# Theta and phi projected in four TensorE passes instead of six, with the high and low parts summed after PSUM

**Profile.** How to read it: one execution, slowest core, us unless ns; L and a number is a source line. 1 busy time by engine, 2 the same in 40 slices (tenths; PEclk the granted TensorE clock), 3 DMA queues, 4 the chain that set the end, 5 groups by cost and what they waited for, 6 DMA issues and landing times. The chain is left out here.

```text
span 2570.0 us, 36882 instructions
## 1 busy us (share of the span) xinstructions
PE 2502.9 (97%) x11256; PEld 1890.6 (74%) x11256; DVE 1954.7 (76%) x2612; ACT 1712.9 (67%) x2974; POOL 1376.4 (54%) x1163
## 2 busy tenths in 40 slices
PE   6999999999999999999999999999999998999998
PEld 4777777777777777777777777777777776888887
DVE  6778787878787878787878787878777874666665
ACT  5677776776767676767777676767676761555555
POOL 4666566666666666666666666666565551111111
PEclk8999999999999999999999999999999999999999
DMA  3344444454545454545444444444544444999995
GB/s 128 100 133 124 131 126 132 133 132 130 135 111 143 114 142 120 141 124 139 126 127 133 124 129 128 127 138 116 149 116 124 105 127 165 328 357 355 355 356 209
DMA packets 191932, 406.84 MB, mean 158 GB/s; under 512 B 89232, under 2 KB 93456, under 8 KB 191760
## 3 DMA queue, kind: packets, MB, share of 16 engines
q1 hardware_dynamic: 155040, 271.07, 33.3%
q0 software_dynamic: 36720, 133.71, 20.4%
HBM read 201.66 MB, written 134.22 MB: 131 GB/s over the span
## 5 line engine op out<-in xcount | busy, mean ns | idle before, releaser
L842 ACT ACTIVATE e_val<-ps_st 128x512 f32<-128x512 f32 x1024 | 594.4, 596 | 370.0 <-PE ps_st L715 368.4
L834 ACT ACTIVATE dump<-ps_scores,neg_max 128x1024 bf16<-128x1024 f32 x503 | 560.0, 1113 | 242.4 <-DVE neg_max L950 239.9
L950 DVE TENSOR_REDUCE neg_max<-ps_scores 128x1 fp32r<-128x1024 f32 x503 | 613.6, 1220 | 101.6 <-PE ps_scores L678 99.5
L1091 POOL TENSOR_TENSOR e_lo<-e_val,e_hi 128x512 fp32r<-128x512 f32 x256 | 329.9, 1289 | 394.7 <-ACT e_hi L851 249.3
L744 PE MATMUL ps_oy<-e_val,g_val 128*128 128x512 f32 x1024 | 524.2, 593 | 0.0
L715 PE MATMUL ps_st<-theta,phi 97*128 97x512 f32 x1024 | 470.7, 460 | 10.5 <-PEq L233 5.7
L1086 POOL CAST e_hi<-e_val 128x512 fp32r<-128x512 f32 x384 | 263.3, 686 | 241.0 <-ACT e_val L842 131.5
L678 PE MATMUL ps_scores<-phi,theta 96*128 96x512 f32 x1006 | 379.5, 458 | 11.7 <-DVE g_pool L918 11.7
L1103 POOL TENSOR_TENSOR y_split<-y_val,y_split 128x1024 fp32r<-128x1024 f32 x127 | 310.9, 2448 | 91.0 <-DVE y_split L1005 91.0
L1073 POOL TENSOR_TENSOR x_lo<-x_raw,x_hi 128x1024 fp32r<-128x1024 f32 x118 | 295.2, 2501 | 61.7 <-ACT x_hi L809 61.7
L678 PEld LDWEIGHTS ps_scores<-phi,theta 96*128 96x128 f32 x1006 | 186.0, 190 | 148.9 <-issue 122.8
(11 more groups left out here) (228 smaller groups left out, 4826.8 us busy)
## 6 DMA issues: line engine op xcount, KB each, us to landing
x_nat<-in_xN SPq DMA_DIRECT2D x128, 512.0 KB, 5.1
y_sum<-y_val POOLq DMA_DIRECT2D x127, 512.0 KB, 5.5
y_spill<-y_val SPq DMA_DIRECT2D x127, 512.0 KB, 3.3
x_raw<-in_xT SPq DMA_DIRECT2D x122, 512.0 KB, 5.6
theta<-y_spill SPq DMA_DIRECT2D x64, 512.0 KB, 6.3
y_split<-y_spill SPq DMA_DIRECT2D x64, 512.0 KB, 6.4
out<-y_val POOLq DMA_DIRECT2D x64, 512.0 KB, 6.1
out<-x_nat POOLq DMA_DIRECT2D x64, 512.0 KB, 6.0
```

The lines of the kernel that those rows point to most:

```text
L834: act.activation(dump[:, k % 2, :], half_of("chunk", k), ACT.Exp, bias=neg_max[:, t % TURNS, j:j + 1].bitcast(F32), accum_out=total[:, t % ...
L842: act.activation(e_val[:, q % RING, :], ps_st[:, q % 2, :], ACT.Exp).then_inc(s_e, 1)
L950: dve.tensor_reduce(neg_max[:, t % TURNS, j:j + 1], half_of("chunk", k), AX.X, ALU.max, negate=True).then_inc(s_max, 1)
L1091: pool.tensor_tensor(e_lo[:, splits(q) % SPLIT_RING, :], e_val[:, q % RING, :], e_hi[:, splits(q) % SPLIT_RING, :].bitcast(F32), ALU.subtr ...
```

**Timings so far.**

- median of 3 runs: 2572.21 us (2570.41 to 2573.1)
- profiled execution: 2571.67 us
- its span: 2570.0 us
- mean granted TensorE clock: 0.994
- TensorE busy: 2502.9 us (97%)
- TensorE weight loads: 1890.6 us (74%)
- VectorE busy: 1954.7 us (76%)
- ScalarE busy: 1712.9 us (67%)
- GpSimd busy: 1376.4 us (54%)

**Computes.**

```python
theta = einsum('bhwc,cd->bhwd', x, w_theta).reshape(B, H * W, -1)          # 4096 x 32
phi = maxpool2x2(einsum('bhwc,cd->bhwd', x, w_phi)).reshape(B, M, -1)      # 1024 x 32
attn = softmax(einsum('bnd,bmd->bnm', theta, phi), axis=-1)                # 4096 x 1024
g = maxpool2x2(einsum('bhwc,cd->bhwd', x, w_g)).reshape(B, M, -1)          # 1024 x 128
attn_g = einsum('bnm,bmd->bnd', attn, g).reshape(B, H, W, -1)
x = sigma * einsum('bhwd,dc->bhwc', attn_g, w_out) + x
# layer 1
f = x_flat - mean(x_flat)                        # 256 x 65536
ff = (1 - EPS) * f @ f.T / (n - 1) + EPS * eye
L = cholesky(ff); out = (inv(L) @ f) * gamma + beta
```

**Modification.** The weights of theta and phi lie side by side with their own rests in one 128-column operand (theta hi, phi hi, theta lo, phi lo: 4 times 32 columns). One pass per channel half over x hi gives both products, and one more per half over x lo uses the first 64 columns: four passes in place of six. PSUM then holds hi parts in partitions 0 to 63 and rests in 64 to 127. ScalarE rounds theta from the PSUM partitions 0 to 31 and copies the rests to SBUF (`rest_tp`, new); VectorE adds the two halves (`sum_tp`, new), and pools phi and takes theta's rest from the sum. The third copy of theta's hi part, which ScalarE's wider write gave before, is made by a DMA (`third_theta`, new). The opening, whose projections keep six passes, holds its weights in `e_hi` and packs `w_tp` for the stream. The projection of g follows in the same step instead of the next. The step tables move, the split blocks are 0, 2, 4, 5 instead of 1, 4, 6, 7; ScalarE rounds two blocks of a tile (one before), VectorE takes the rest of one (two before), GpSimd rounds two (three before) and takes the rests of three (two before).

```diff
...
     CHUNK_STEPS = range(0, STEPS, STEPS // CHUNKS)
-    PROJ_STEPS = (1, 7, 11, 17, 21, 27, 31, 37)
+    PROJ_STEPS = (1, 5, 11, 17, 21, 25, 33, 37)
     MOMENT_STEPS = (15, 29, 43, 59)
     TURN_STEP = 51
-    XHI_STEPS = (4, 10, 13, 19, 28, 29, 34, 42)
-    PHI_STEPS = (6, 12, 18, 19, 24, 33, 40, 42)
-    SPLIT = (1, 4, 6, 7)
-    REST_ON_VECTOR = (1, 4)
-    HALF_ON_SCALAR = (6,)
+    XHI_STEPS = (3, 11, 16, 19, 28, 32, 34, 42)
+    STACK_STEPS = (10, 13, 19, 21, 27, 28, 36, 40)
+    SPLIT = (0, 2, 4, 5)
+    REST_ON_VECTOR = (4,)
+    HALF_ON_SCALAR = (4, 5)
     Y_RING = 4
...
-        w_tp_hi = sb("w_tp_hi", [P, CC, P], F32R)
-        w_tp_lo = sb("w_tp_lo", [P, CC, P], F32R)
+        w_tp = sb("w_tp", [P, CC, P], F32R)
...
+        tp_val = sb("tp_val", [P, 2, NT])
...
-        s_phi2 = [sem("s_phi2_0"), sem("s_phi2_1")]
+        s_tprest = sem("s_tprest")
+        s_sum = sem("s_sum")
+        s_copied = [sem("s_copied0"), sem("s_copied1")]
...
+        o_packed = sem("o_packed")
...
-        w3_hi, w3_lo = w_tp_hi[:, :, :], w_tp_lo[:, :, :]
+        w3_hi = e_hi[:, 0, :].rearrange("p (a d) -> p a d", d=P)[:, 0:CC, :]
+        w3_lo = e_hi[:, 1, :].rearrange("p (a d) -> p a d", d=P)[:, 0:CC, :]
         first_pool = e_val[0:DA, 0:2, :].rearrange("p r n -> p (r n)")
...
                                               ).then_inc(o_wo, 1)
+                        if k == 3:
+                            for n, raw in enumerate((w_t, w_p)):
+                                dve.tensor_copy(w_tp[:, :, n * DA:(n + 1) * DA], raw[:, :, :]).then_inc(o_packed, 1)
+                            for n, raw in enumerate((w_t, w_p)):
+                                dve.wait_ge(o_packed, n + 1)
+                                dve.tensor_tensor(w_tp[:, :, (n + 2) * DA:(n + 3) * DA], raw[:, :, :],
+                                                  w_tp[:, :, n * DA:(n + 1) * DA].bitcast(F32), ALU.subtract
+                                                  ).then_inc(o_packed, 1)
                         if k == TILES - 2:
...
                         sp.dma_start(phi[DA:2 * DA, buf, cols].bitcast(F32),
-                                     phi[0:DA, buf, cols].bitcast(F32)).then_inc(s_phi2[buf], 16)
+                                     phi[0:DA, buf, cols].bitcast(F32)).then_inc(s_copied[buf], 16)
+
+                    def third_theta(k):
+                        buf, place = which(k)
+                        cols = slice(place * NT, (place + 1) * NT)
+                        sp.wait_ge(s_th_hi, k + 1)
+                        sp.dma_start(theta[2 * DA:3 * DA, buf, cols].bitcast(F32),
+                                     theta[0:DA, buf, cols].bitcast(F32)).then_inc(s_copied[buf], 16)
...
                         t, b = divmod(q, MB)
-                        if b == 7 and t + 2 < rows:
+                        if b == 6 and t + 2 < rows:
                             turn_max(t + 2)
-                        k = projected(q, XHI_STEPS, 4)
+                        k = projected(q, XHI_STEPS, 2)
                         if k is not None and k + 4 < loads:
                             load_xt(k + 4)
-                        k = projected(q, PHI_STEPS, 3)
+                        k = projected(q, STACK_STEPS, 2)
                         if k is not None:
+                            third_theta(k)
                             second_phi(k)
-                        if b == 7 and t >= 1:
+                        if b == 6 and t >= 1:
                             store_y(t - 1)
...
                         elif kind == "project":
-                            pe.wait_ge(s_th_lo, k + 1)
+                            pe.wait_ge(s_th_hi, k + 1)
+                            pe.wait_ge(s_sum, k + 1)
                             pe.wait_ge(s_gpool, k + 1)
...
                             pe.wait_ge(s_xhi, k - 1)
-                        for cc in range(CC):
-                            pe.matmul(acc, w_tp_hi[:, cc, :], x_hi[:, slot, cc, :], start=(cc == 0), stop=False)
-                            pe.matmul(acc, w_tp_lo[:, cc, :], x_hi[:, slot, cc, :], start=False, stop=False)
+                        pe.matmul(acc, w_tp[:, 0, :], x_hi[:, slot, 0, :], start=True, stop=False)
                         if k >= 2:
...
                         for cc in range(CC):
-                            last = pe.matmul(acc, w_tp_hi[:, cc, :], x_lo[:, slot, cc, :],
-                                             start=False, stop=(cc == CC - 1))
+                            pe.matmul(acc[0:2 * DA, :], w_tp[:, cc, 0:2 * DA], x_lo[:, slot, cc, :],
+                                      start=False, stop=False)
+                        last = pe.matmul(acc, w_tp[:, 1, :], x_hi[:, slot, 1, :], start=False, stop=True)
                         last.then_inc(s_tp, 1)
...
                             done = TILES * image
-                            pe.wait_ge(s_phi2[image % 2], 16 * TILES * ((image + 1) // 2))
+                            pe.wait_ge(s_copied[image % 2], 32 * TILES * ((image + 1) // 2))
                             pe.wait_ge(s_philo, done)
...
                         attend(q)
-                        if due(q - 1, "project") is not None:
-                            item_rest(at_step[q - 1][0])
                         if q in at_step and q > 0:
                             item(at_step[q][0])
+                            if at_step[q][1] == "project":
+                                item_rest(at_step[q][0])
                             if at_step[q][1] == "moments":
...
+                    def rest_tp(k):
+                        act.wait_ge(s_tp, k + 1)
+                        if k >= 2:
+                            act.wait_ge(s_sum, k - 1)
+                        act.copy(tp_val[2 * DA:, k % 2, :], half_of("project", k)[2 * DA:, 0:NT]).then_inc(s_tprest, 1)
+
                     def theta_hi(k):
...
                         act.wait_ge(s_tp, k + 1)
-                        act.copy(theta[0:SHIFT, buf, place * NT:(place + 1) * NT],
-                                 half_of("project", k)[0:SHIFT, 0:NT]).then_inc(s_th_hi, 1)
+                        act.copy(theta[0:DA, buf, place * NT:(place + 1) * NT],
+                                 half_of("project", k)[0:DA, 0:NT]).then_inc(s_th_hi, 1)
...
                             theta_hi(k)
+                            rest_tp(k)
                         k = due(q - 1, "turn_g")
...
                             round_e(q + SPLIT_AHEAD)
-                        k = projected(q, PHI_STEPS)
+                        k = projected(q, STACK_STEPS)
                         if k is not None:
...
+                    def sum_tp(k):
+                        dve.wait_ge(s_tprest, k + 1)
+                        if k >= 2:
+                            dve.wait_ge(s_phipool, k - 1)
+                            dve.wait_ge(s_th_lo, k - 1)
+                        dve.tensor_tensor(tp_val[0:2 * DA, k % 2, :], half_of("project", k)[0:2 * DA, 0:NT],
+                                          tp_val[2 * DA:, k % 2, :], ALU.add).then_inc(s_sum, 1)
+
                     def pool_phi(k):
-                        dve.wait_ge(s_tp, k + 1)
+                        dve.wait_ge(s_sum, k + 1)
                         if k >= 2:
...
                         dve.tensor_reduce(pooled(phi_pool[:, k % 2, :]),
-                                          window(half_of("project", k)[SHIFT:, 0:NT]),
+                                          window(tp_val[DA:2 * DA, k % 2, :]),
                                           AX.XY, ALU.max).then_inc(s_phipool, 1)
...
                         dve.wait_ge(s_th_hi, k + 1)
-                        dst = theta[DA:2 * DA, buf, place * NT:(place + 1) * NT]
-                        dve.tensor_tensor(dst, half_of("project", k)[DA:2 * DA, 0:NT],
-                                          dst.bitcast(F32), ALU.subtract).then_inc(s_th_lo, 1)
+                        cols = slice(place * NT, (place + 1) * NT)
+                        dve.wait_ge(s_sum, k + 1)
+                        dve.tensor_tensor(theta[DA:2 * DA, buf, cols], tp_val[0:DA, k % 2, :],
+                                          theta[0:DA, buf, cols].bitcast(F32), ALU.subtract).then_inc(s_th_lo, 1)
...
                             weight_scale(t)
-                        k = due(q - 1, "project")
+                        k = due(q - 2, "project")
+                        if k is not None:
+                            sum_tp(k)
+                        k = due(q - 2, "project")
                         if k is not None:
                             pool_phi(k)
-                        k = due(q - 1 - 1, "project")
+                        k = due(q - 0 - 1, "project")
                         if k is not None:
...
                             rest_e(q + REST_AHEAD)
-                        k = due(q - 1, "project")
-                        if k is not None:
-                            theta_lo(k)
```

(13 more changed lines are left out.)

**Outcome.** Change in run time: -0.93%.

| | before | after |
|---|---|---|
| median, same chip | 2572.65 us (4 runs) | 2548.62 us (4 runs, 2546.27 to 2551.26) |
| ratio | | 0.9907, 95% interval 0.9895 to 0.9919 |
| profiled span | 2570.0 us | 2549.3 us |
| first transposed scores of the stream start at | 53.7 us | 60.4 us |
| TensorE busy | 2502.9 us | 2466.4 us |

The account below looks back on a forecast made before the run. TensorE was taken to bound the stream, busy 393 of 400 us. From 2572 us, 56 us of saved passes came off and 6 us was added back, giving 2522 us, range 2500 to 2558.

Parts of the forecast that it names:

- TensorE bounds the stream: Stream: TensorE busy 393 of 400 us; two 512-column passes fewer, 0.47 us saved in each of 120 projections, 56 us in all.
- The loads of the other engines: Stream: ScalarE to about 312 of 390 us, VectorE near 81%, GpSimd below 70%; none passes TensorE on average.
- The distance to the waiting chunk is much the same: Projection's PSUM half: release after ScalarE's copy and VectorE's sum, where g's pooling stood; the 0.83 us gap an image shrinks.
- a few new waits take back 5 to 10 us: TensorE in the stream: a few new waits of the 0.83 us gap's size, counted as 6 us in the sum.
- ScalarE's work chained before VectorE's sum: Rival: ScalarE at 80%; late release or e rest holds TensorE 0.83 us every projection, 100 us, 2616 us; slower 0.08.
- VectorE's prices: VectorE per tile: the sum adds about 0.69 us, priced by the theta rest of like shape; one e rest of 0.97 us goes.
- The opening costs 1 us more: Opening, before the stream: packing the weights takes about 1 us.

**Why the prediction was wrong.**

It foresaw 2522 us, and 2548.6 us was measured. The main cause is one collision in an image: a small VectorE subtraction that starts just behind a long one of GpSimd takes 2.50 us instead of 0.28 and makes TensorE wait 2.00 us. Step by step:

- **TensorE bounds the stream, and two passes of 0.23 us less in each of 120 projections are worth 56 us: right, and a little less in size.** A 128-column and a 64-column weight pass both start 0.23 us apart in the new kernel, and an image's work on TensorE fell by 3.47 us, 52 us over 15 images.
- **The loads of the other engines: right on average.** ScalarE went from 283 to 313 us of 400, VectorE from 321 to 326, GpSimd from 247 to 268. None passes TensorE. But an average share can't say when two engines meet, and the forecast of the waits rested on it.
- **"The distance to the waiting chunk is much the same", and a few new waits take back 5 to 10 us: this step failed, and it is the main cause of the outcome.** It looked only at the PSUM halves that a projection leaves. The half that TensorE now waits for is one that a chunk of scores leaves, through VectorE's maximum and ScalarE's exponentials. TensorE waits 2.00 us once an image for a PSUM half, 30 us in 15 images, and after eight of these waits its granted clock was half for about 3.4 us, at about 1.5 us each. The waits of before, 0.83 us an image (which the forecast expected to shrink) and 0.87 us (before the moments' first matmul), went away, and one of 0.41 us came in their place. The cause of the 2.00 us is one small VectorE instruction, the rest of phi, 32x128 elements, 0.28 us by itself: it started 0.04 us after GpSimd's subtraction for x_lo (2.40 us) and took 2.50 us. The maximum behind it, ScalarE's exponentials and the release of the half came as much later. With that one GpSimd subtraction cut to an eighth the kernel took 2511.0 us (one run); with nothing changed but the order of VectorE's two subtractions in that step, the whole work done, it took 2522.1 us (2519.8 to 2523.6) beside 2573.1 us before. So the collision cost 26 to 38 us, as much as the whole miss or more; the forecast had allowed 6 us for all new waits.
- **"ScalarE's work chained before VectorE's sum" as the danger: wrong engine.** ScalarE had waited 3.73 us for VectorE when it released the half, and the shorter GpSimd subtraction and the other order on VectorE both left its load alone. With one rounding of a tile moved from ScalarE to GpSimd the kernel did take 2521.2 us (one run), but its trace shows that VectorE's phi rest then started 0.15 us before GpSimd's subtraction and took 0.28 us: the move shifted the meeting. How much ScalarE's lighter load gave besides isn't separated by that run, but its time is within 1 us of that with the other order. The sum does hold a half once the first collision is out of the way: a wait of 1.02 us an image is in the kernel with the other order, after a theta rest that took 1.50 us beside another GpSimd subtraction. The forecast's price of 0.83 us at every projection, 2616 us in all, didn't come: the change as made has its 2.00 us and its 0.41 us wait once an image each.
- **VectorE's prices: the missed sign.** The forecast priced the sum at 0.69 us (measured 0.683) and left theta's rest at its 0.68 us. But theta's rest used to read one operand from PSUM, and all 120 took 0.682 to 0.685 us. Now it reads both from SBUF, at 0.68 to 1.41 us, mean 0.90, and it stands ahead of phi's rest and pushes it into GpSimd's long subtraction. The mean of 0.97 us for VectorE's rest of the exponentials in the trace before, an instruction with both operands in SBUF, was already a sign: its median is 0.69 us, and the longest took 3.18 us while GpSimd subtracted. The Trainium skill, "SBUF — State Buffer", section "Who interferes with whom", says that a VectorE instruction with two SBUF inputs contends with a GpSimd instruction that reads SBUF, through a shared read port, while one with at most one SBUF input, outside VectorE's two-port modes, doesn't; and that the order of issue decides who is blocked. The traces agree: the phi rest took 2.50 us when it started 0.04 us behind and 0.28 us when it started 0.15 us ahead, and the sum, which reads one operand from PSUM, never took over 0.684 us. Of the 120 phi rests after the change, the 45 that ran beside no GpSimd instruction took 0.285 us at most.
- **The opening costs 1 us more: too small.** The stream started at 60.4 us in place of 53.7 in the profiled executions. The last packing subtraction (128x64 elements) took 2.45 us beside a GpSimd subtraction, where its twin had 0.23 us. The first matmul also came at 8.54 in place of 7.12 us, since a weight landed later, and the granted clock of the opening was lower (0.88 in place of 0.93); these differ from run to run, and how the 6.7 us divide among the three isn't separated. With the packing on GpSimd the stream started at 53.7 us again, but the time of 2547.5 us (2545.8 to 2553.1) can't be told from 2548.6.

By these sizes the sum, in profiled spans, is 2570.0 - 52 (passes) + 11 (2.41 us of listed waits an image in place of 1.70) + 12 (clock) + 7 (opening) + 2 (the last image, which has no projection, and the stage behind it) = 2550 us, where 2549.3 was measured. The clock's 12 and the opening's 7 us are of one execution.

**What to carry to other kernels.**

When a change moves an operand of a VectorE subtraction from PSUM to SBUF, or adds such a subtraction with both inputs in SBUF, look for what GpSimd runs at that moment: here its price was not that of its size, 0.28 us, but GpSimd's whole instruction, 2.50 us. Put the short ones where GpSimd is idle or ahead of its long instruction: that order brought back 26 us here, and GpSimd's own instruction went from 2.40 to 2.58 us. The smallest, the median and the greatest duration of one shape (0.282, 0.585 and 2.511 us for the phi rest), when far apart, show the collisions that a mean and a busy share hide; and the engine that is named in a wait may only be passing on another's delay.

**What the runs showed of the hardware.**

- A VectorE instruction of 0.28 us is listed with 2.50 us when it starts behind a GpSimd subtraction of 2.40 us: the time it was held counts as busy, so VectorE's 326 us of 400 contain waiting.
- A difference of 0.2 us in when two engines meet decided 2 us of waiting an image, and with it some 27 us of 2549: the phi rest 0.04 us behind GpSimd's subtraction in the change as made, 0.15 us ahead of it with one rounding moved from ScalarE to GpSimd.
- Idle stretches of 2.00 us on TensorE were followed by half the granted clock in eight of 15 cases in the change as made and in ten of 15 with the packing on GpSimd; after those of 0.8 to 1.0 us, in the kernels before and with the other order on VectorE, none was seen in the stream.
